# A decoder block on one core: the attention steps written out, and two products of a step in another order

**Trace summary.** How to read it: one execution, slowest core, us unless ns; L and a number is a source line. 1 busy time by engine, 2 the same in 40 slices (tenths; PEclk the granted TensorE clock), 3 DMA queues, 4 the chain that set the end, 5 groups by cost and what they waited for, 6 DMA issues and landing times.

```text
span 1100.4 us, 32519 instructions
## 1 busy us (share of the span) xinstructions
PE 970.2 (88%) x11444; PEld 883.9 (80%) x11445; DVE 643.7 (58%) x1949; ACT 590.7 (54%) x1564; POOL 360.5 (33%) x599
## 2 busy tenths in 40 slices
PE   5999999899898998999975599999999999999970
PEld 4788888788686877888763599999999999999960
DVE  2567667576565665776764354646464656465436
ACT  2555555455454554555642455656665656565634
POOL 0224444244344343444433123222322222322223
PEclk9999999899898998999985699999999999999985
DMA  6111331111111111110031225242524252522237
GB/s 227 31 36 40 115 102 49 40 45 59 31 59 41 50 41 50 41 50 31 26 106 32 57 48 131 42 124 38 136 41 117 50 134 38 134 39 40 48 38 305
DMA packets 55823, 78.70 MB, mean 72 GB/s; under 512 B 5616, under 2 KB 44784, under 8 KB 55472
## 3 DMA queue, kind: packets, MB, share of 16 engines
q1 hardware_dynamic: 39984, 57.45, 16.6%
q0 software_dynamic: 13536, 18.16, 9.8%
q10 hardware_dynamic: 2208, 1.73, 0.6%
HBM read 51.04 MB, written 28.66 MB: 72 GB/s over the span
## 4 chain that ended last, share of the span: by engine, by line
PE 76%; ACT 10%; issue 6%; DVE 4%; DMA 1%; ACTq 1%; POOL 1%; DVEq 0%; POOLq 0%; SPq 0%
PE bank L684 17%; PE bank L695 15%; PE bank L420 6%; PE bank L442 5%; PE bank L457 4%; PE bank L531 3%; PE bank L557 3%; PE bank L602 3%; PE bank L432 3%; PE bank L510 3%; PE bank L482 3%; ACT q_own L738 2%; PE bank L477 2%; ACT h_f L887 2%; ACT qkT L736 1%
## 5 line engine op out<-in xcount | busy, mean ns | idle before, releaser
L881 ACT ACTIVATE h_hi<-bank,bfc_s 128x256 fp32r<-128x256 f32 x288 | 140.0, 486 | 175.9 <-PE bank L684 175.8
L1282 POOL DMA_INDIRECT residual_sum<-y_w,meta_i x72 | 117.6, 1633 | 343.7 <-DVE y_w L1158 332.7
L1134 DVE TENSOR_TENSOR h_lo<-h_f,h_hi 128x256 fp32r<-128x256 f32 x288 | 122.7, 426 | 178.8 <-ACT h_f L887 176.6
L684 PE MATMUL bank<-xs_hi,w_hi 128*128 128x256 f32 x576 | 167.5, 291 | 16.0 <-DVE xs_lo L1116 8.9
L684 PE MATMUL bank<-xs_lo,w_hi 128*128 128x256 f32 x576 | 163.6, 284 | 0.0
L695 PE MATMUL bank<-w_hi,h_lo 128*128 128x256 f32 x576 | 162.6, 282 | 0.0
L695 PE MATMUL bank<-w_hi,h_hi 128*128 128x256 f32 x576 | 162.4, 282 | 0.0
L684 PE MATMUL bank<-xs_hi,w_lo 128*128 128x256 f32 x576 | 162.1, 281 | 0.0
L695 PE MATMUL bank<-w_lo,h_hi 128*128 128x256 f32 x576 | 161.1, 280 | 0.0
L887 ACT ACTIVATE h_f<-bank,bfc_s 128x256 f32<-128x256 f32 x288 | 139.9, 486 | 0.0
L684 PEld LDWEIGHTS bank<-xs_hi,w_hi 128*128 128x128 f32 x576 | 109.5, 190 | 19.1 <-issue 19.1
(11 more groups left out here) (163 smaller groups left out, 2017.5 us busy)
## 6 DMA issues: line engine op xcount, KB each, us to landing
rows<-sent_rows SPq DMA_DIRECT2D x37, 258.0 KB
xcT<-in_turned SPq DMA_DIRECT2D x32, 256.0 KB, 3.3
w_raw<-in_w_fc SPq DMA_DIRECT2D x8, 1024.0 KB, 6.6
w_raw<-in_w_proj SPq DMA_DIRECT2D x8, 1024.0 KB, 10.4
x_t<-in_x SPq DMA_DIRECT2D x32, 128.0 KB, 2.6
residual_sum<-x_row SPq DMA_DIRECT2D x32, 128.0 KB, 2.6
last_in<-residual_sum SPq DMA_DIRECT2D x8, 512.0 KB, 7.4
result<-last_out SPq DMA_DIRECT2D x8, 512.0 KB, 2.7
```

The lines of the kernel that those rows point to most:

```text
L684: last = mm(ps_h[j % 4][:, 0:SLOT], w[:, at:at + P], v[:, k, :], start=(n == 0), stop=(n == 3 * NCH - 1))
L881: A(h_hi[j % 4][:, :], ps_h[j % 4][:, 0:SLOT], ACT.Gelu_apprx_tanh, bias=bias)
L1134: V.tensor_tensor(h_lo[j % 4][:, :], h_f[j % 2][:, :], h_hi[j % 4][:, :].bitcast(f32), ALU.subtract).then_inc(s["h_split"], 1)
L1282: G.indirect_dma_start(total, bass.IndirectOffsetOnAxis(meta_i[:, half:half + 1], 0), y_w[:, half, :], None, compute_op=ALU.add)\
```

**Old kernel.**

| | before |
|---|---|
| time, median of 3 runs | 1100.36 us (1100.25 to 1101.39) |
| profiled execution: its time, its span | 1102.18 us, 1100.4 us |
| TensorE matmul busy | 970.2 us (88%) |
| TensorE weight load busy | 883.9 us (80%) |
| VectorE busy | 643.7 us (58%) |
| ScalarE busy | 590.7 us (54%) |
| GpSimd busy | 360.5 us (33%) |
| mean granted TensorE clock | 0.949 |

**Task.**

```python
# retention, 16 heads of 16
q, k, v = split_heads(x @ W_qkv)
ret = einsum('bhtd,bhsd->bhts', q, k) * decay
r = einsum('bhts,bhsd->bhtd', ret, v) + einsum('bhtd,hde->bhte', q, past_kv) * 256.0
yn = (r - mean(r)) * rsqrt(var(r) + EPS) * gn_weight + gn_bias      # over a whole sequence
x = layernorm(x + yn)
# cross-attention, causal, 16 heads of 16
w = softmax(where(causal, (x @ Wq.T) @ (ctx @ Wk.T).T / 4, -inf))
x = layernorm(x + (w @ (ctx @ Wv.T)) @ Wo.T + bo)
# experts: the two largest of eight
p, idx = top_k(softmax(x @ router_w.T), 2); p = p / sum(p)
h = gelu_new(x @ w_fc[e] + b_fc[e]); y = sum over the two e of p_e * (h @ w_proj[e] + b_proj[e])
out = layernorm(x + y)
```

**Patch.** The loop goes: the steps 0 to 35 are all written out, on all engines, and `At` holds a plain number. On TensorE `att_values` now stands ahead of `prep_qk`. On ScalarE `o_out` stands ahead of `qk_out`, and `x2_again` goes from the place behind `qk_out` to the end of the step. In the other programs the order stays; only the arguments change, as in the first lines of SyncE's `step` here.

```diff
 class At:
 
 
-    def __init__(self, loop, k):
-        self.n = ROUND * loop + k
-        self.r = k % ROUND
-        self.g = loop + k // ROUND
-        self.fixed = isinstance(loop, int)
+    def __init__(self, n):
+        self.n, self.r, self.g = n, n % ROUND, n // ROUND
 
     def exists(self):
-        return not self.fixed or 0 <= self.n < B
+        return 0 <= self.n < B
...
-            return c.fixed and c.n < k
+            return c.n < k
 
         def run(stage, c, *more):
             if c.exists():
                 stage(c, *more)
 
-        def steps(eng, step, between=None):
-
-            step(0, -1)
+        def steps(step, between=None):
+
+            step(-1)
             if between:
                 between()
-            for k in range(LEAD):
-                step(0, k)
-            with eng.Fori(LEAD // ROUND, B // ROUND - 1) as loop:
-                for k in range(ROUND):
-                    step(loop, k)
-            for k in range(B - ROUND, B + DRAIN):
-                step(0, k)
+            for k in range(B + DRAIN):
+                step(k)
...
-            def step(loop, k):
+            def step(k):
                 if k >= 0:
-                    run(load, At(loop, k + 3))
-                run(store_total, At(loop, k - 3))
-                if isinstance(loop, int) and k == LEAD - 1:
+                    run(load, At(k + 3))
+                run(store_total, At(k - 3))
...
-                        if k == 0 and (not c.fixed or c.n + 2 < B):
+                        if k == 0 and (c.n + 2 < B):
...
-                if not c.fixed or c.n + 2 < B:
+                if c.n + 2 < B:
...
-            def step(loop, k):
-                run(ret_scores, At(loop, k))
-                run(att_back, At(loop, k - 3))
-                run(x1_turn, At(loop, k - 1))
-                run(prep_v, At(loop, k))
-                run(att_proj, At(loop, k - 3))
-                run(qx, At(loop, k - 1))
-                run(att_scores, At(loop, k - 2))
-                run(ret_values, At(loop, k))
-                run(rank, At(loop, k - 4))
-                run(prep_kx, At(loop, k + 1))
-                run(x2_turn, At(loop, k - 3))
-                run(gn_mean, At(loop, k))
-                run(y_back, At(loop, k))
-                run(max_scores, At(loop, k - 1))
-                run(prep_qk, At(loop, k + 1))
-                run(att_values, At(loop, k - 2))
-                run(logits, At(loop, k - 3))
-                run(max_turn, At(loop, k - 1))
-                run(o_turn, At(loop, k - 2))
+            def step(k):
+                run(ret_scores, At(k))
+                run(att_back, At(k - 3))
+                run(x1_turn, At(k - 1))
+                run(prep_v, At(k))
+                run(att_proj, At(k - 3))
+                run(qx, At(k - 1))
+                run(att_scores, At(k - 2))
+                run(ret_values, At(k))
+                run(rank, At(k - 4))
+                run(prep_kx, At(k + 1))
+                run(x2_turn, At(k - 3))
+                run(gn_mean, At(k))
+                run(y_back, At(k))
+                run(max_scores, At(k - 1))
+                run(att_values, At(k - 2))
+                run(prep_qk, At(k + 1))
+                run(logits, At(k - 3))
+                run(max_turn, At(k - 1))
+                run(o_turn, At(k - 2))
 
             def between():
                 pe.wait_ge(s["got_small"], 16)
                 pe.wait_ge(s["cleared"], 1)
 
-            steps(pe, step, between)
+            steps(step, between)
...
-            def step(loop, k):
-                run(att_back_out, At(loop, k - 3))
-                run(x1_T_out, At(loop, k - 1))
-                run(v_out, At(loop, k))
-                run(qx_out, At(loop, k - 1))
+            def step(k):
+                run(att_back_out, At(k - 3))
+                run(x1_T_out, At(k - 1))
+                run(v_out, At(k))
+                run(qx_out, At(k - 1))
                 for r in range(2):
-                    run(att_exp, At(loop, k - 2), r)
-                run(y_out, At(loop, k))
+                    run(att_exp, At(k - 2), r)
+                run(y_out, At(k))
                 for r in range(2, NT):
-                    run(att_exp, At(loop, k - 2), r)
-                run(kx_out, At(loop, k + 1))
-                run(x2_T_out, At(loop, k - 3))
-                run(gap_exp, At(loop, k - 4))
-                run(qk_out, At(loop, k + 1))
-                run(x2_again, At(loop, k - 3))
-                run(o_out, At(loop, k - 2))
-                run(max_hi_out, At(loop, k - 1))
-                run(max_out, At(loop, k - 1))
-                if isinstance(loop, int) and k == 0:
+                    run(att_exp, At(k - 2), r)
+                run(kx_out, At(k + 1))
+                run(x2_T_out, At(k - 3))
+                run(gap_exp, At(k - 4))
+                run(o_out, At(k - 2))
+                run(qk_out, At(k + 1))
+                run(max_hi_out, At(k - 1))
+                run(max_out, At(k - 1))
+                run(x2_again, At(k - 3))
+                if k == 0:
...
```

More of the change, by code:

```diff
@@ L323, in store_total @@
                     .then_inc(s_total[c.r], 16)
-            load(At(0, 0))
+            load(At(0))
             sp.dma_start(wqk_s[:, :, :], w_qkv[:, 0:2 * C].rearrange("(k p) n -> p k n", p=P))\
@@ L328, in _ @@
             sp.dma_start(decay[:, :, :], decay_c).then_inc(s["got_decay"], 16)
-            load(At(0, 1))
+            load(At(1))
             sp.dma_start(bits_f, bits_c).then_inc(s["got_mix"], 16)
             sp.dma_start(wo_s[:, :, :], wo_t.rearrange("(k p) n -> p k n", p=P)).then_inc(s["got_late"], 16)
-            load(At(0, 2))
+            load(At(2))
             def load_weights(e):
@@ L340, in load_weights @@
                     .then_inc(s_wraw, 16)
-            def step(loop, k):
+            def step(k):
                 if k >= 0:
-                    run(load, At(loop, k + 3))
-                run(store_total, At(loop, k - 3))
-                if isinstance(loop, int) and k == LEAD - 1:
+                    run(load, At(k + 3))
+                run(store_total, At(k - 3))
+                if k == LEAD - 1:
                     sp.dma_start(bfc_s[:, :, :], b_fc).then_inc(s["consts_expert"], 16)
@@ L354, in step @@
                     load_weights(1)
-            steps(sp, step)
+            steps(step)
             sp.wait_ge(s["counts_ready"], 1)
@@ L621, in rank @@
                 pe.wait_ge(s["picked"], c.n + 1)
-                if not c.fixed or c.n + 1 < B:
+                if c.n + 1 < B:
                     pe.wait_ge(s["ln2_chain"], LN2 * (c.n + 1) + 1)
@@ L853, in _ @@
             act.wait_ge(s["got_small"], 16)
-            steps(act, step, between)
+            steps(step, between)
             act.wait_ge(s["gap_exp"], B)
@@ L1045, in split_lo, with step @@
                     dve.sem_inc(s["raw_split"], 1)
-            def step(loop, k):
+            def step(k):
                 for r in range(NT):
[L1049 to L1056, removed]
-                for r in range(NT):
[L1058 to L1064, removed]
+                    run(ret_decay, At(k), r)
+                run(ln2_stats, At(k - 3))
+                run(pick, At(k - 4))
+                run(ln2_norm, At(k - 3))
+                run(put, At(k - 4))
+                run(gn_moments, At(k))
+                run(gn_centre, At(k))
+                run(ln1_stats, At(k))
+                for r in range(NT):
+                    run(att_max, At(k - 1), r)
+                run(max_twice, At(k - 1))
+                run(ln1_sum, At(k))
+                run(lg_out, At(k - 3))
+                run(max_split, At(k - 1))
+                run(att_norm, At(k - 2))
+                run(ln1_norm, At(k))
                 if SPLIT <= k < SPLIT + HC // SPLITS:
@@ L1082, in _ @@
             dve.wait_ge(s["zeroed"], 1)
-            steps(dve, step)
+            steps(step)
             ch = Chain(dve, s["tab_chain"], 0)
@@ L1246, in send, with step @@
                                          x2_row[c.r][k][:, :], None).then_inc(s_sent[c.r], 16)
[L1248 to L1255, removed]
+            def step(k):
+                run(xb_, At(k))
+                run(rstd, At(k - 3), l2rstd[:, :], l2var[:, :], "ln2_var", "ln2_rstd")
+                run(gn_rstd, At(k))
+                run(shares, At(k - 4))
+                run(rstd, At(k), l1rstd[:, :], l1var[:, :], "ln1_var", "ln1_rstd")
+                run(x1_bo_, At(k))
+                run(send, At(k - 4))
             pool.wait_ge(s["got_gn"], 32)
@@ L1260, in _ @@
             pool.wait_ge(s["zeroed"], 1)
-            steps(pool, step)
+            steps(step)
             for half in range(HALVES):
```

**After the run.** New time over old: 0.9696, so faster.

The changed kernel took 1066.7 us, median of 4 runs (1065.8 to 1069.3), against 1100.34 us (1100.25 to 1101.39) for the kernel before: a ratio of 0.9696, 95% interval 0.9677 to 0.9716. The two profiled executions differ by 1100.4 - 1065.8 = 34.6 us of span. The first matmul of the experts starts at 584.0 us in place of 618.2, thus 34.2 us earlier: the attention stage gave nearly all of it, and the expert stage lasts as long as it did.

A forecast was written before the change was run, and what follows sets the result against it. The prediction took TensorE to bound the attention stage (busy 15.80 of 16.54 us a step). It summed 1100.4 - 23.9 (loop returns) - 11 (order of calls) = 1065.5 us, predicting 1066 us, between 1058 and 1078.

The forecast's parts named there:

- 23.9 us were forecast: Attention stage, four loop returns: written out, those steps cost what others do, saving 6.52 + 3 x 5.78 = 23.9 us.
- The stop that a long straight program could bring: Attention stage: instructions run out every fourth of 36 steps, nine stops of 5.78 us, total 1117 us; slower: chance 0.03.
- 11 us were forecast: End of each attention step: the new order of calls saves 0.35 us for 31 steps, 11 us.
- the step that explained it: Attention step's end: values' evacuation runs during the projection, so retention scores start 0.4 us earlier and the chain follows.
- 0.4 was forecast: Attention step: retention scores start about 0.1 us after q_own's later end at 259.84, 0.4 us earlier than before.
- by about as much: Chain through the row maxima feeding the next turns: moves forward about as much as the scores, 0.4 us.
- 0.35 us a step were forecast: Attention step: gain from the new order, counted for 31 steps, within TensorE's idle time of 0.74 us.

**Why the time came out as forecast, and which step of the prediction failed.**

The forecast was 1066 us within 1058 to 1078, and 1066.7 us was measured. The main cause of the gain is that TensorE no longer returns to the start of a loop of four attention steps: with the steps written out and the calls in their old order the kernel took 0.9781 (0.9765 to 0.9797) of the time before, which is 24.1 us (22.3 to 25.9) of the 33.6 us. The rest, about 9.4 us, comes from ScalarE's and TensorE's order of calls, and there the prediction named the wrong part of the change.

**The loop: 23.9 us were forecast from the length of the steps around two returns, 24.1 us measured.** The prediction read from the trace that TensorE's wait at four places was for issue, for no other engine, and that the lower clock behind it makes the step still longer. Both hold. With TensorE alone in the loop and the other engines' programs written out, the kernel took 1092.54 us, and TensorE waited 13.2 us for issue in four stops, 13.6 us in the kernel before; with the other engines in the loop and TensorE written out it took 1067.84 us, with no such stop. So it is TensorE's own return. The others' returns cost nothing that can be measured; whether these engines stop at all, or stop while they have slack, the runs don't separate. A stop of 3.2 to 3.6 us brings 2.2 to 2.8 us more of low clock: the granted clock was 0.50 for 4 us behind the first one, and the next step's scores came 19.37 us after the stopped ones in place of 16.54.

Why TensorE stops is shown in part. In each of the four stops of the kernel before the only DMA packet is one of instructions, and its queue moves 71 packets with TensorE's loop (in the kernel before as with TensorE looped alone) and 66 in the six kernels without it. Where TensorE returned over a body of one wait at the same four places, the kernel took 1067.68 us; the wait for issue was 0.2 us each, and the clock stayed at 1.00. So a return as such is cheap, and the return over the long body is dear. That its instructions have to be brought in again is inferred from these packets, and no run separates this from another effect of a long body; in the first stop the packet is over about 1 us in, and the trace names no cause for the other 2.6 us. The Trainium skill, "Runtime: NRT & Kernel Launch", section "Instruction fetch mechanics", says that a taken branch to a target outside the pages of instructions then held forces a fetch by DMA before the engine can go on; the packet in the stop and the cheap short return agree with it. At which length of body the cost begins no run here shows; this one has four steps of about 250 matmuls and as many weight loads each, nearly 2000 instructions, and the waits.

**The stop that a long straight program could bring did not come.** The strongest case for a slower kernel was that 36 steps in a row run out of instructions every four steps, for 1117 us. From 130 to 430 us the changed kernel has no wait for issue on TensorE among its idle time, and from the scores of the eighth step to those of the thirtieth every step lasts 16.16 to 16.19 us. The kernel before showed it in part already: its written-out steps 5 to 7 and the steps within a pass of the loop all lasted 16.5 to 16.6 us.

**The order of the calls: 11 us were forecast, about 9.4 us measured, but the step that explained it failed.** The whole times give 9.4 us with an uncertainty of about 2.8 us (an estimate from the two intervals), so that they agree with 11 us. The prediction had the value products' place in front of the query/key projection move the retention scores forward, because the evacuation of the value products, att_o, then runs during the projection. It gave no part of the gain to a third call that the change moves: a copy of 128x256 elements for the routing, which ScalarE ran between q_own (the queries that the scores need) and att_o. With the steps written out, the step lasted 16.54 us in the old order, 16.24 us with the copy alone moved to the end of the step, 16.47 to 16.48 us with the products and their evacuations alone swapped, and 16.18 us with both. So of 0.36 us the copy gives 0.30 and the swap 0.06 to 0.07.

The chain that sets the step shows why. TensorE turns (transposes) the row maxima only when att_o has left its bank of PSUM (before: a wait of 0.74 us a step); ScalarE's max_hi follows, then VectorE's max_split and att_n, then TensorE's next turn. With the swap, att_o is early, but the projection ends 1.0 us later, and max_hi stands behind its evacuation on ScalarE. While the copy stood there too, max_hi started after the retention scores, and TensorE waited 0.27 us for att_n in place of the wait for att_o. The prediction followed q_own to the scores and was right so far: with the swap alone they started 4.54 us after the first of the two products in place of 5.04, 0.5 us earlier where 0.4 was forecast. It took the rest of the chain along "by about as much"; that clause is where it broke, since the row maxima move only if ScalarE is free at that moment: the turn of att_n came 1.42 us behind the scores in place of 1.07, and the step gained 0.07 us. That 0.35 us a step were forecast and 0.36 us measured is luck: the change moved the copy along, and the copy gives most of it.

What stays open: with the copy alone moved the whole kernel took 1073.63 us, and with the products alone swapped 1074.52 us, beside 1101.96 us for the kernel before. The first is 0.44% below the written-out old order where 31 steps of 0.30 us would be 0.8%, the second 0.37% where 31 steps of 0.07 us would be 0.2%. By whole times the two parts thus look about equal, and the middle steps don't show why. For the copy the profiled execution shows where the rest went, its first and last steps: the scores of the seventh step start at 105.9 us, with the old order at 103.2 us, and the end takes 1 us longer. For the swap the profiled execution, of 1077.25 us, was the slowest of four (the others took 1073.14 to 1074.57 us) and doesn't show the median's gain; the gap between 0.37% and 0.2% is also within the intervals. The shares of the order's two parts therefore hold for the middle steps, not for the whole times.

**What to carry to other kernels.**

Look in the waits of the engine that bounds the kernel for "issue" at equal distances: where its period is that of a loop body, price it by the whole step around it, with the clock behind the stop, and write out that engine's program first; the loops of the other engines cost nothing here. When a change moves several calls of an in-order engine, follow every one of them to the end of the chain: a short copy for a later stage, standing ahead of the evacuation for which the bounding engine waits, cost more of a middle step here (0.30 us) than the order of two products of 2 and 1 us (0.07 us). Check a reordering by the length of a step in the middle of the stage, since whole times carry the start and the end as well.

**What the runs showed of the hardware.**

A return of TensorE over a body of nearly 2000 instructions stopped it for 3.2 to 3.6 us, and with the low clock behind it cost 5.7 to 6.5 us; a return over one wait cost 0.09 to 0.16 us. ScalarE, VectorE, GpSimd and SyncE returned over bodies of four steps without any cost to the time (0.9687 against 0.9696). Behind the first stop, in which TensorE had done nothing for 3.62 us, the granted clock was 0.50 (1.2 GHz); it was 1.00 in the windows of the steps without a stop. The Trainium skill, "TensorE: Matmul & The Clock Gate", section "Part 1: The HAM clock gate", has the clock drop to half when TensorE goes idle; the row of 0.50 behind the stop agrees.
